# Columns stored load by load, the last two tiles loaded in windowed pieces, their flags made on DVE and summed on ACT

## The edit

The columns lie in DRAM load by load, each load a contiguous block of 128 rows followed by a gap of 36 KB. Tile 6 (the last but one) is loaded as 8 pieces of 896 columns (448 KB) through the ring, tile 7 as 6 such pieces and three of 768, 640 and 384 columns, which go to the memory of the 16-bit halves of x once TensorE is done with them. A piece is issued once the piece five before it has landed; the first ones wait for the whole loads before them. For all pieces but the last two DVE only writes one-byte flags, into the mask's memory, and ACT sums them in a copy with an accumulator. The last two pieces are counted on DVE as before, the last one with the sum of all others as its start.

```diff
-DEG_PARTS = [[DEG_CHUNK] * 4] * (TILES - 1) + [[DEG_CHUNK] + [1536, 1216, 896, 640, 480, 352, 256]]
+DEG_PARTS = [[DEG_CHUNK] * 4] * (TILES - 2) + [[DEG_CHUNK // 2] * 8] + [[DEG_CHUNK // 2] * 6 + [768, 640, 384]]
 assert all(sum(parts) == OTHERS for parts in DEG_PARTS)
 SUMS = 1 + max(len(parts) for parts in DEG_PARTS)
+COL_GAP = 9 * R
+
+RING_PIECES = len(DEG_PARTS[TILES - 2])
+LAST_PARTS = DEG_PARTS[TILES - 1]
+LAST_FIRST = [sum(LAST_PARTS[:k]) for k in range(len(LAST_PARTS))]
+LAST_SUMMED = len(LAST_PARTS) - 2
+WINDOW = 5
...
+def cols_layout():
+
+    starts, at = {}, 0
+    for t, parts in enumerate(DEG_PARTS):
+        for part, length in enumerate(parts):
+            starts[t, part] = at
+            at += P * length + COL_GAP
+    return starts, at
...
-    for t, parts in enumerate(DEG_PARTS):
+    for t, parts in enumerate(DEG_PARTS[:TILES - 1]):
...
-    cols = nc.dram_tensor("cols", [TILES, P, OTHERS], FP32, kind="ExternalInput").ap()
+    col_starts, col_size = cols_layout()
+    cols = nc.dram_tensor("cols", [col_size], FP32, kind="ExternalInput").ap()
...
-        h_hi = sb("h_hi", [P, H_BATCHES * BATCH, F], FP16)
-        h_lo = sb("h_lo", [P, H_BATCHES * BATCH, F], FP16)
+        h_parts = sb("h_parts", [P, 2, H_BATCHES * BATCH, F], FP16)
+        h_hi = h_parts[:, 0, :, :]
+        h_lo = h_parts[:, 1, :, :]
+        last_in = h_parts[:, :, :, :].rearrange("p a g f -> p (a g f)").bitcast(FP32)
+        last_flags = mask[:, 0:OTHERS // R, :].rearrange("p g r -> p (g r)")
+        ring_flags = mask[:, OTHERS // R:2 * OTHERS // R, :].rearrange("p g r -> p (g r)")
         flags = sb("flags", [P, 2, DEG_CHUNK], U8)
-        own_flags = sb("own_flags", [P, R], BF16)
+        own_flags = sb("own_flags", [P, 2, R], BF16)
...
+                piece = n - (len(adj_order) - RING_PIECES)
+                if 0 <= piece < WINDOW:
+
+                    sp.wait_ge(*adj_loaded(n - piece - 3 + piece // 2))
+                elif piece >= WINDOW:
+                    sp.wait_ge(*adj_loaded(n - WINDOW))
                 if load[0] == "row":
                     sp.dma_start(adj_ring[:, n % SLOTS, 0:ROW_GROUPS * R], rows_from(load[1])).then_inc(s_adj[n % SLOTS], 16)
                 else:
-                    _, t, _, first, length = load
-                    sp.dma_start(adj_ring[:, n % SLOTS, 0:length], cols[t, :, first:first + length])\
+                    _, t, part, _, length = load
+                    sp.dma_start(adj_ring[:, n % SLOTS, 0:length], cols_from(t, part))\
                       .then_inc(s_adj[n % SLOTS], 16)
                 n += 1
+
+            sp.wait_ge(s_h_used, BATCHES)
+            for k, (first, length) in enumerate(zip(LAST_FIRST, LAST_PARTS)):
+                if k < WINDOW:
+                    sp.wait_ge(*adj_loaded(n - WINDOW + k))
+                else:
+                    sp.wait_ge(s_last[k - WINDOW], 16)
+                sp.dma_start(last_in[:, first:first + length], cols_from(TILES - 1, k)).then_inc(s_last[k], 16)
...
+            def sum_flags(k, made, flags_at, t, part):
+
+                act.wait_ge(*made)
+                if k == 0:
+                    act.wait_ge(s_own, TILES)
+                if k >= 2:
+                    act.wait_ge(s_summed, k - 1)
+                nc.scalar.activation(own_flags[:, k % 2, 0:DEG_PARTS[t][part]], flags_at.bitcast(FP8), ACT.Copy,
+                                     accum_out=deg_parts[:, t, 1 + part:2 + part]).then_inc(s_summed, 1)
+
+            for part in range(RING_PIECES):
+                _, t, _, first, length = degrees[len(degrees) - RING_PIECES + part]
+                sum_flags(part, (s_adj_used, adj_index["deg", t, part] + 1), ring_flags[:, first:first + length],
+                          t, part)
+            for part in range(LAST_SUMMED):
+                first, length = LAST_FIRST[part], LAST_PARTS[part]
+                sum_flags(RING_PIECES + part, (s_last_flags, part + 1), last_flags[:, first:first + length],
+                          TILES - 1, part)
...
+            def make_ring_flags(i):
+
+                _, t, part, first, length = degrees[i]
+                n = adj_index["deg", t, part]
+                dve.wait_ge(*adj_loaded(n))
+                if part == 0:
+                    dve.wait_ge(s_h_used, BATCHES)
+                nc.vector.tensor_scalar(ring_flags[:, first:first + length], adj_ring[:, n % SLOTS, 0:length], 0.0,
+                                        float(ONE_FP8), ALU.not_equal, ALU.mult).then_inc(s_adj_used, 1)
+
+            def make_last_flags(k):
+
+                dve.wait_ge(s_last[k], 16)
+                first, length = LAST_FIRST[k], LAST_PARTS[k]
+                nc.vector.tensor_scalar(last_flags[:, first:first + length], last_in[:, first:first + length], 0.0,
+                                        float(ONE_FP8), ALU.not_equal, ALU.mult).then_inc(s_last_flags, 1)
...
+            make_ring_flags(ring_pieces[0])
+            add_degrees(0, last - 1)
+            make_ring_flags(ring_pieces[1])
+            invert_degrees(0, last - 1)
+            for t in range(last - 1):
+                make_ring_flags(ring_pieces[2 + t])
+                finish(t)
+            make_last_flags(0)
+            make_last_flags(1)
+            add_degrees(last - 1, last)
+            make_last_flags(2)
+            invert_degrees(last - 1, last)
+            make_last_flags(3)
             finish(last - 1)
-            add_degrees(last, TILES)
+            for k in range(4, LAST_SUMMED):
+                make_last_flags(k)
+
+            k = LAST_SUMMED
+            first, length = LAST_FIRST[k], LAST_PARTS[k]
+            dve.wait_ge(s_last[k], 16)
+            dve.wait_ge(s_deg, deg_steps[0])
+            dve.wait_ge(s_adj_used, adj_index["deg", last - 2, 3] + 1)
+            deg_step(nc.vector.tensor_scalar(flags[:, 0, 0:length], last_in[:, first:first + length], 0.0, None,
+                                             ALU.not_equal, ALU.add, accum_out=deg_parts[:, last, 1 + k:2 + k]))
+            dve.wait_ge(s_summed, RING_PIECES + LAST_SUMMED)
+            dve.wait_ge(s_deg, deg_steps[0])
+            deg_step(nc.vector.tensor_reduce(last_sum[:, :], deg_parts[:, last:TILES, :], AX.X, ALU.add))
+
+            k = LAST_SUMMED + 1
+            first, length = LAST_FIRST[k], LAST_PARTS[k]
+            dve.wait_ge(s_last[k], 16)
+            dve.wait_ge(s_deg, deg_steps[0])
+            deg_step(nc.vector.tensor_scalar(flags[:, 1, 0:length], last_in[:, first:first + length], 0.0,
+                                             last_sum[:, 0:1], ALU.not_equal, ALU.add,
+                                             accum_out=deg[:, last:TILES]))
             invert_degrees(last, TILES)
```

More of the change, by code:

```diff
@@ L128, in build_program @@
         deg_parts = sb("deg_parts", [P, TILES, SUMS], FP32)
+        last_sum = sb("last_sum", [P, 1], FP32)
         deg = sb("deg", [P, TILES], FP32)
@@ L143, in build_program @@
         s_adj = [sem(f"adj_loaded{n}") for n in range(SLOTS)]
+        s_last = [sem(f"last_tile_loaded{k}") for k in range(len(LAST_PARTS))]
+        s_last_flags = sem("last_tile_flags_made")
+        s_summed = sem("flags_summed")
         s_w = sem("w_loaded")
@@ L170, in x_from, with cols_from @@
             return x[batch, 0:P * BATCH * F].rearrange("(p g f) -> p g f", p=P, g=BATCH)
+        def cols_from(t, part):
+            start = col_starts[t, part]
+            return cols[start:start + P * DEG_PARTS[t][part]].rearrange("(p w) -> p w", p=P)
         def x_at(batch):
@@ L275, in count_own @@
                     act.wait_ge(s_deg_zeroed, 1)
-                nc.scalar.activation(own_flags[:, :], mask[:, t, :].bitcast(FP8), ACT.Copy,
+                nc.scalar.activation(own_flags[:, 0, :], mask[:, t, :].bitcast(FP8), ACT.Copy,
                                      accum_out=deg_parts[:, t, 0:1]).then_inc(s_own, 1)
@@ L374, in add_degrees @@
                 dve.wait_ge(s_own, end)
-                dve.wait_ge(s_adj_used, adj_index["deg", end - 1, len(DEG_PARTS[end - 1]) - 1] + 1)
+                if end <= TILES - 2:
+                    dve.wait_ge(s_adj_used, adj_index["deg", end - 1, len(DEG_PARTS[end - 1]) - 1] + 1)
+                else:
+                    dve.wait_ge(s_summed, RING_PIECES)
                 deg_step(nc.vector.tensor_reduce(deg[:, first:end], deg_parts[:, first:end, :], AX.X, ALU.add))
@@ L388, in finish @@
                                                in1=x_own[:, t, :], op0=ALU.mult, op1=ALU.add).then_inc(s_final, 1)
-            last = TILES - 1
[L393 to L403, removed]
+            def make_ring_flags(i):
[11 more added lines that the diff above has]
+                                        float(ONE_FP8), ALU.not_equal, ALU.mult).then_inc(s_last_flags, 1)
+            last = TILES - 1
             assert TILES == 8
@@ L422, in _ @@
                     counted += 1
-            for i in range(counted, len(degrees)):
```

(21 more changed lines are left out.)

## The computation

```python
A = (adj != 0)                       # 8192 x 8192, about 0.2% ones and the diagonal
hidden = relu(layernorm(x)) @ W + b  # x is 8192 x 256, W is 256 x 256
deg = sum(A, axis=0)                 # column sums
out = x + A @ hidden / deg[:, None]
```

## The kernel as it stood

| | before |
|---|---|
| time, median of 2 runs | 227.51 us (226.98 to 228.03) |
| time of the profiled execution | 227.52 us |
| its span on the slowest core | 226.0 us (223.3 to 226.0 us over the cores) |
| DVE busy | 168.2 us (74%) |
| ACT busy | 66.2 us (29%) |
| TensorE busy | 155.6 us (69%) |
| share of the chain of waits: DMA / DVE / ACT | 79% / 9% / 3% |
| read from HBM / written | 71.57 MB / 1.05 MB |
| 896 KB column load, issue to landing | 17.6 us |

### Profiler output for the unedited kernel

The page is one execution under the profiler, slowest core; times in us unless marked ns, Lnnn a source line. Parts: engine busy times, 40 slices in busy tenths (PEclk is TensorE's granted clock), DMA queues, the critical chain, the costliest instruction groups (busy, mean ns, idle before and its releaser), DMA issues.

```text
span 226.0 us, 2498 instructions; the slowest of 8 cores (223.3 to 226.0 us)
## 1 busy us (share of the span) xinstructions
PE 155.6 (69%) x688; PEld 74.0 (33%) x688; DVE 168.2 (74%) x344; ACT 66.2 (29%) x119; POOL 37.4 (17%) x23
## 2 busy tenths in 40 slices
PE   0016999999999999999999899799769700000000
PEld 0001444444444444444444344344358500000000
DVE  0379898877875898787686769649876776889885
ACT  0175456354562552523325044150130000000000
POOL 1004341330312113033033040312000000000000
PEclk9999999999999999999999999999958955555555
DMA  6999999999999999999999999999999999999981
GB/s 122 291 349 335 312 339 353 316 351 341 321 348 336 341 342 347 332 320 343 342 312 338 351 343 334 332 344 339 338 335 331 334 348 331 334 336 341 330 287 63
DMA packets 13327, 72.77 MB, mean 322 GB/s; under 512 B 1409, under 2 KB 2818, under 8 KB 9218
## 3 DMA queue, kind: packets, MB, share of 16 engines
q1 hardware_dynamic: 13168, 72.36, 95.6%
q10 hardware_dynamic: 146, 0.26, 0.4%
HBM read 71.57 MB, written 1.05 MB: 321 GB/s over the span
## 4 chain that ended last, share of the span: by engine, by line
DMA 79%; DVE 9%; issue 5%; ACT 3%; SPq 1%; DVEq 0%; ACTq 0%
DMA adj_ring<-rows 48%; DMA adj_ring<-cols 28%; DMA x_own<-x 3%; ACT h_full L258 3%; DVE flags L362 2%; DVE mask L348 2%; DVE veps L325 2%; DVE stats L315 1%; ACT L248 1%; DVE mv L322 1%; SPq L210 0%; DVE rstd L338 0%; DVE newt L336 0%; DVE newt L333 0%; SPq L217 0%
## 5 line engine op out<-in xcount | busy, mean ns | idle before, releaser
L362 DVE TENSOR_SCALAR_CACHE_REDUCE flags<-adj_ring 128x1792 uint8<-128x1792 f32 (+7 forms) x36 | 64.9, 1811 | 16.3 <-DMA adj_ring<-cols 16.1
L457 PE MATMUL ps_z<-mask,h_hi 128*128 128x512 fp8e5 x256 | 67.3, 386 | 2.7 <-POOL h_lo L239 2.7
L457 PE MATMUL ps_z<-mask,h_lo 128*128 128x512 fp8e5 x256 | 66.6, 383 | 0.0
L348 DVE TENSOR_SCALAR mask<-adj_ring 128x2048 uint8<-128x2048 f32 x32 | 46.1, 1440 | 20.2 <-DMA adj_ring<-rows 20.2
L239 POOL TENSOR_TENSOR h_lo<-h_full,h_hi 128x1024 f16<-128x1024 f32 x16 | 36.6, 2289 | 115.8 <-ACT h_hi L269 115.8
L446 PE MATMUL ps_count<-mask,ones 128*128 128x512 fp8e5 x128 | 33.7, 386 | 17.8 <-DVE mask L348 17.8
L258 ACT ACTIVATE h_full<-x_ring,shift,rstd 128x256 f32<-128x256 f32 x56 | 29.1, 591 | 25.9 <-DVE shift L341 25.9
L457 PEld LDWEIGHTS ps_z<-mask,h_hi 128*128 128x128 f16 x256 | 25.2, 99 | 34.7 <-issue 5.7
L457 PEld LDWEIGHTS ps_z<-mask,h_lo 128*128 128x128 f16 x256 | 25.3, 99 | 31.1 <-issue 1.6
L446 PEld LDWEIGHTS ps_count<-mask,ones 128*128 128x128 f16 x128 | 12.4, 99 | 33.4 <-issue 19.2
L315 DVE BATCH_NORM_STATS2 stats<-x_ring 128x6 f32<-128x256 f32 x56 | 19.6, 413 | 0.0
(11 more groups left out here) (25 smaller groups left out, 39.3 us busy)
## 6 DMA issues: line engine op xcount, KB each, us to landing
adj_ring<-rows SPq DMA_DIRECT2D x32, 1024.0 KB, 20.8
adj_ring<-cols SPq DMA_DIRECT2D x29, 896.0 KB, 17.6
x_ring<-x SPq DMA_DIRECT2D x14, 512.0 KB, 16.9
x_own<-x SPq DMA_DIRECT2D x2, 512.0 KB, 7.4
adj_ring<-cols SPq DMA_DIRECT2D x1, 768.0 KB, 17.2
out<-x_own SPq DMA_DIRECT2D x1, 768.0 KB, 8.2
adj_ring<-cols SPq DMA_DIRECT2D x1, 608.0 KB, 15.9
adj_ring<-cols SPq DMA_DIRECT2D x1, 448.0 KB, 14.4
```

The source lines that it names most:

```text
L348: nc.vector.tensor_scalar(mask[:, g:g + ROW_GROUPS, :].rearrange("p g r -> p (g r)"), adj_ring[:, n % SLOTS, 0:ROW_GROUPS * R], 0.0, float ...
L362: nc.vector.tensor_scalar(flags[:, i % 2, 0:length], adj_ring[:, n % SLOTS, 0:length], 0.0, None, ALU.not_equal, ALU.add, accum_out=deg_pa ...
L457: last = nc.tensor.matmul(ps_z[fh][ih][:, :], h_part[:, h_slot(g), fh * P:(fh + 1) * P], moving(g, ih), start=(g == 0 and h_part is h_hi), ...
```

## Measured

The kernel needs nearly the same time, 0.31% less.

| | before | changed |
|---|---|---|
| time, median | 227.1 us (225.80 to 228.79, 42 runs) | 226.32 us (225.48 to 227.99, 43 runs) |
| ratio to the kernel before | | 0.9969, 95% interval 0.9957 to 0.9981 |
| profiled execution | 227.52 us | 226.22 us |
| its span on the slowest core | 226.0 us (223.3 to 226.0) | 224.7 us (222.6 to 224.7) |
| DVE / ACT busy | 168.2 / 66.2 us | 160.3 / 81.5 us |

The change is a small gain: 0.9969 of 227.1 us is 0.7 us less. A second measurement, on another chip, gave 0.9959 (0.9936 to 0.9981).

What follows compares the result with a forecast made beforehand. The prediction took the kernel to be bound by its DMA transfers, with slack on DVE and the tail setting the end. From 227.5 us it took 0.2 (storage), 0.7 (tail) and 0.6 (engines together): 226.0 us, 80% range 224.4 to 227.8.

Steps and rivals of the forecast that it cites:

- within 2%: Whole kernel: time stays within 2% of the kernel before, chance 92%; faster by over 2% had 5%, slower 3%.
- The term for the tail: After the last column landing: shorter work on DVE gives back 0.2 to 1.2 us; 0.7 us booked.
- one count of 384 columns: New tail on DVE: this count takes 0.52 to 0.65 us; with reciprocal and finish about 1.6 us.
- up to 1 us: End of the kernel before: its last piece landed somewhere up to 1 us after the wait ending at 221.07 us.
- keeping the engines together: Last loads, from 218 us: just five pieces in flight hold the DMA engines closer together, estimated gain 0.6 us.
- the way to a slower kernel: Last 22 us: 2.2 MB in flight lets fast engines run dry, shorter packets cost rate; 1.5 us lost, 228.1 us.
- The term for the storage: Column loads: contiguous storage brings at most about 1% of under 60 us; 0.2 us booked.
- moving the sums to ACT is off the path: Last two tiles: ACT needs under 1.04 us a piece, one arrives every 1.4 us; no gain booked.

## Review

### Why the prediction was right, and which terms of it were not

**Direction and time.** Forecast were 226.0 us (224.4 to 227.8) and "within 2%"; 226.32 us was measured. The forecast gain was 1.5 us, the measured one 0.7 us, ratio 0.9969 (0.9957 to 0.9981). It was made of three terms. That the time came out so near is in part luck: the forecast started from 227.5 us, the median of two runs, where 42 runs gave 227.1; 1.5 us less than that would have been 225.6.

**The main cause of the gain** is the shorter work on DVE behind the last column landing, and it needs the sums on ACT. With only the sums put back on DVE, and the storage, the pieces and the window kept, the time was that of the kernel before, ratio 1.0005 (0.9981 to 1.0030) against 0.9969 (0.9957 to 0.9981), and on the mean of the timed runs 0.6 us (0.2 to 1.1) above the changed kernel with the old storage on the same chip. Its slowest core made the last six counts without waiting for any landing after the first, and had two of them still to do when the last piece landed; it ended 1.1 us later than a core of the changed kernel whose last piece landed at the same 220.9 us. From the last landing to the end of DVE's work the profiled kernel before took 2.67 us on the mean of its cores and the changed one 2.13 us (2.36 in a profile on another chip). In part this is argued: each figure of a profile is of one execution, the kernel before with contiguous columns had 2.41 us too without a gain in time, and the sums were put back on one chip alone.

**The term for the tail, 0.7 us, had about the right size.** The three last counts and the finish behind them give way to one count of 384 columns, forecast at 0.52 to 0.65 us and measured at 0.61, and about 1.6 us in all, measured 1.54 us from the start of that count. The last old piece landed 0.65 us after the point from which the forecast counted ("up to 1 us"). The mean tail fell by 0.54 us, by 0.30 to the second profile. It came out smaller because the 640 piece often lands so near to the 384 one that its count of 0.82 us and a reduce run first: then the tail is 2.5 us instead of 1.7. Four of eight cores had more than 2.2 us.

**The term that is least borne out: keeping the engines together brings the last column forward, 0.6 us.** The window did bring them together: the 16 parts of one load landed 3.2 to 5.9 us apart before at the end, and 1.4 to 2.1 us with it. In the profiles the last column did land earlier with it, at 219.5 us against 219.8 in the same kernel without it, and at 221.8 against 222.5 on the second chip. But one profile each is little: the kernel before with and without the new storage lay 0.7 us apart too. Over all timed runs the span, averaged over the eight cores, was 0.5 us (0.3 to 0.7) shorter with the window on one chip, in a pair that differs in the storage too, and 0.2 us (-0.03 to 0.5) on the other. The slowest core, which sets the time, showed 0.2 us on either chip, not clear of nothing (-0.2 to 0.7 and -0.3 to 0.7). So the direction was right as far as can be told; of the 0.6 us booked, 0.2 us stands in the time by the middle values, and the size stays open.

The other side of the window, the dry stretch that the prediction named as the way to a slower kernel, came as well: 264 GB/s instead of 329 to 344 between 190 and 200 us on the core with the widest spread. No cost of it can be seen: that core's last column landed at 220.9 us, and that of a core of like spread in the kernel without the window (6.9 us on the mean of its loads, against 7.4) at the same 220.9. But that core had a dry stretch of its own, of 260 GB/s from 200 to 210 us, so the pair does not tell what a dry stretch costs.

**The term for the storage, 0.2 us,** was of the right order and can't be told from nothing: contiguous columns alone gave 0.9994 (0.9976 to 1.0011), 0.1 us.

**A step that was too simple: "moving the sums to ACT is off the path".** ACT's side of it was right, with 0.94 us a piece, and 1.1 us from one to the next with the reading of the accumulator, against one every 1.4 us. DVE's was not looked at. DVE idle in the mean of a long stretch does not mean idle at the end: with sums a piece costs it 1.08 us and 0.08 for the accumulator, the finishes add 0.48 each, and on a core whose landings are late and bunched that is a backlog at the end of the loads. So the prediction booked nothing for the part of the change without which no gain was left; its tail of one count of 384 columns rests on a DVE that keeps up.

### What to carry to other kernels

For a kernel that ends on its loads, count the work that the consuming engine has between the last landing and the last store, on the core with the widest spread of landings and not on the mean one: there the last pieces come together, and here moving half of their work to an idle engine was worth 0.6 us of the time, which the mean load of the engine did not suggest. Limiting the loads in flight does bring the engines' parts of a load together; what that brings has to be measured, and here it showed more clearly in the span averaged over the cores than in that of the slowest one, which sets the time. When landings are read from semaphores, count those of the loads alone: a store can land between the last loads, as in the kernel without the window. A gain of 0.3% here needed intervals of 0.1 to 0.3% from many runs, and one profile for each kernel orders two variants no better than that; the mean span of all cores over all runs is a finer measure.

### What was unexpected of the hardware

- The 16 parts of one load land far apart: between 170 and 195 us by 3 to 5 us on the mean of a core's loads on most cores, by 8.0 us on the widest, and which core is widest changes from one profile to the next.
- With half loads in the window the DMA engines were 100% busy and moved less: 305 GB/s from 200 to 210 us in the kernel with the old storage, then 351 from 210 to 218 us. Why the busy share hides this was not tried.
- Halving the loads in a ring of fixed slots is a window by itself: without any wait on landings, a ring of 7 slots with loads of 448 KB still let two cores fall to 260 and 266 GB/s over 10 us, where the kernel before had 321 or more.
